# Half-precision copies made a turn earlier, and a new order on VectorE, in a two-layer convolution

**Profile.** The page is one execution under the profiler, slowest core; times in us unless marked ns, Lnnn a source line. Parts: engine busy times, 40 slices in busy tenths (PEclk is TensorE's granted clock), DMA queues, the critical chain, the costliest instruction groups (busy, mean ns, idle before and its releaser), DMA issues.

```text
span 10014.1 us, 436345 instructions
## 1 busy us (share of the span) xinstructions
PE 8753.9 (87%) x161186; PEld 5804.4 (58%) x161186; DVE 8281.7 (83%) x25336; ACT 5476.4 (55%) x13698; POOL 394.9 (4%) x1701
## 2 busy tenths in 40 slices
PE   2989889898898988989899898988989889898898
PEld 1474665746557475564755647466474665746557
DVE  6898888978888888888888878888897888978877
ACT  2474654736547365563745637455474654736547
POOL 2000000000000000000000000000000000000000
PEclk9999999999999999999999999999999999999999
DMA  5344443444434444344444434434344443444433
GB/s 152 104 129 122 106 124 103 129 121 106 125 103 130 118 110 123 105 126 115 116 121 106 125 105 126 123 106 124 104 128 121 107 124 103 129 120 107 124 87 78
DMA packets 743210, 1160.26 MB, mean 116 GB/s; under 512 B 108488, under 2 KB 250616, under 8 KB 742728
## 3 DMA queue, kind: packets, MB, share of 16 engines
q1 hardware_dynamic: 742856, 1155.14, 43.9%
HBM read 877.88 MB, written 276.82 MB: 115 GB/s over the span
## 4 chain that ended last, share of the span: by engine, by line
PE 46%; DVE 28%; issue 13%; ACT 7%; DVEq 2%; DMA 2%; SPq 1%; ACTq 0%; POOL 0%; POOLq 0%
PE tps L432 27%; PE tps L433 9%; DVE yp L781 6%; ACT xparts L620 6%; DVE xparts L969 5%; DVE bst L759 5%; DVE acc L959 3%; DVE acc L958 3%; PE pj L418 3%; PE tps L508 2%; DVE xparts L971 2%; DVE halo L786 2%; PE tps L515 1%; DVE halo L785 1%; PE pf L486 1%
## 5 line engine op out<-in xcount | busy, mean ns | idle before, releaser
L432 PE MATMUL tps<-xs,wc 128*128 128x512 f32 x6144 | 2846.7, 599 | 27.0 <-POOL halo L353 27.0
L508 PE MATMUL tps<-wring,xparts 32*128 32x64 f32 x32768 | 1888.9, 294 | 930.0 <-DVE xparts L971 930.0
L508 PEld LDWEIGHTS tps<-wring,xparts 32*128 32x128 f32 x32768 | 1530.4, 187 | 1318.9 <-DVE xparts L971 965.8
L432 PEld LDWEIGHTS tps<-xs,wc 128*128 128x128 f32 x6144 | 1142.7, 189 | 1601.4 <-issue 1601.3
L591 ACT ACTIVATE yp<-tps 128x256 f32<-128x256 f32 x1024 | 648.7, 634 | 2419.4 <-PE tps L433 2419.4
L661 ACT ACTIVATE tcols<-tps 128x1024 f32<-128x1024 f32 x1024 | 1049.5, 1025 | 1437.1 <-PE tps L515 1437.1
L515 PE MATMUL tps<-wring,xparts 32*128 32x64 f16 x98304 | 1682.1, 190 | 0.0
L515 PEld LDWEIGHTS tps<-wring,xparts 32*128 32x128 f16 x98304 | 1638.3, 103 | 0.1
L969 DVE TENSOR_TENSOR xparts<-acc,xparts 128x512 f16<-128x512 f32 x1024 | 709.1, 692 | 537.0 <-ACT xparts L620 537.0
L433 PE MATMUL tps<-halo,wh 96*128 96x512 f32 x2048 | 1048.2, 592 | 0.0
L857 DVE SCALAR_TENSOR_TENSOR x<-tps,sm,yp 128x256 f32 x1024 | 495.3, 484 | 588.6 <-ACT yp L591 449.8
(11 more groups left out here) (200 smaller groups left out, 12756.7 us busy)
## 6 DMA issues: line engine op xcount, KB each, us to landing
xs<-in_x SPq DMA_DIRECT2D x2048, 256.0 KB, 3.8
out<-halo SPq DMA_DIRECT2D x1024, 256.0 KB
halo<-in_x SPq DMA_DIRECT2D x3072, 64.0 KB, 2.6
wring<-wj_scratch SPq DMA_DIRECT2D x1024, 128.0 KB, 4.3
wj_scratch<-wring SPq DMA_DIRECT2D x64, 128.0 KB, 2.3
x<-in_d_all SPq DMA_DIRECT2D x1, 1152.0 KB
x<-in_e_main SPq DMA_DIRECT2D x1, 576.0 KB
tr<-in_trig SPq DMA_DIRECT2D x1, 256.0 KB
```

What stands on the lines that cost most here:

```text
L432: nc.tensor.matmul(cps[u], wc[:, t], xs[:, u // 2, u % 2, t:t + W], start=t == 0, stop=False)
L508: nc.tensor.matmul(tps[:, o:o + 4 * C], xn[rows, v, sg, p], wplain[rows, u], start=True, stop=False)
```

**Starting point.**

| | before |
|---|---|
| time, median of 3 runs | 10012.8 us |
| the profiled execution: its own time | 10015.87 us |
| its span in the trace | 10014.1 us |
| TensorE matmul busy | 8753.9 us (87%) |
| TensorE weight load busy | 5804.4 us (58%) |
| VectorE busy | 8281.7 us (83%) |
| ScalarE busy | 5476.4 us (55%) |
| mean granted TensorE clock | 0.973 of full speed |

**Task.**

```python
# layer 0: a 3x3 convolution whose kernel is mixed from 3 experts, for each image
pooled = x.mean(axis=(2, 3))
routing = softmax(pooled @ fc_w.T + fc_b, axis=1)
kernels = einsum('bn,noihw->boihw', routing, w_experts)
out = conv(pad(x, 1, mode='reflect'), kernels) + bias
# layer 1: a 3x3 complex convolution in the frequency domain
X = rfftn(x, axes=(-2, -1))
Xr, Xi = real(X), imag(X)
Yr = conv(Xr, wr) - conv(Xi, wi) + b_real
Yi = conv(Xr, wi) + conv(Xi, wr) + b_imag
out = irfftn(complex(Yr, Yi), axes=(-2, -1))

x = x + layer0(group_norm(x))
x = x + layer1(group_norm(x))
```

**Patch.** In turn k ScalarE no longer makes the high parts of strip k+1 between the column copy and the normalising; it makes those of strip k+2 as the last thing of the turn, behind the output copy. The high parts of strip 1 are made once ahead of the loop. On VectorE the unfold of strip k-2 now comes ahead of the subtractions of strip k+1. The operations, their shapes and the buffers stay as they are.

```diff
@@ ScalarE, ahead of the loop
                 nc.scalar.activation(f16[:], ffull, ACT.Copy).then_inc(s["g1_fl"], 1)
+                products_high(b * NS + 1, 1)
@@ ScalarE, mix_turn
                                              ACT.Copy).then_inc(s["t_copied"], 1)
-                        if not (last and u == UN - 1):
-                            products_high(k + 1, 1 - v)
                         if not (last and u >= UN - 2):
                             normalise(k + 2, i + 2, v)
                         if not (isinstance(it, int) and it == 0 and u == 0):
                             keep_output(k - 1, i - 1, 1 - v)
+                        if not (last and u >= UN - 2):
+                            products_high(k + 2, v)
@@ VectorE, mix_turn
+                        if not (first and u < 2):
+                            unfold(k - 2, i - 2, v, (b * (NS // 2) + it * 2 + (u - 2) // 2 + 1) * 16)
                         if not (last and u == UN - 1):
                             products_low(k + 1, 1 - v)
-                        if not (first and u < 2):
-                            unfold(k - 2, i - 2, v, (b * (NS // 2) + it * 2 + (u - 2) // 2 + 1) * 16)
```

**Effect.** New time over old: 0.9492, so faster.

The changed kernel took 9506.27 us, the median of 4 runs (9500.67 to 9514.04), against 10014.42 us for the kernel before, the median of 4 runs of the same session. The ratio is 0.9492, with a 95% interval from 0.9475 to 0.9508: 508 us less. The profiled execution had a span of 9497.3 us, 516.8 us less than the one of before, at the same mean granted TensorE clock, 0.973.

The account below looks back on a forecast made before the run. With the half-precision copies out of the ring, VectorE's own work was to bind at about 4.6 us a turn. Most of its 537.0 us wait goes, a fifth kept: about 430 us less, 9,585 us, range 9,490 to 9,730.

Parts of the forecast that it names:

- a ring through three engines: Mix stage, TensorE, ScalarE and VectorE: said to set the old turn at 5.05 us, with VectorE waiting 0.52 us on average.
- The new limit: Mix stage after the change: VectorE's own work binds at about 4.6 us a turn, with TensorE behind it at 4.19 us.
- The path through ScalarE: Mix stage: copies, column copy, normalising, then VectorE's products, overlapping in part; estimated at 3.9 to 4.4 us, under VectorE's 4.6.
- The side on which it could have been slower: ScalarE's copies ahead of the next column copy: without overlap 5.2 us a turn, 10,170 us; slower by over 0.2%, chance 0.05.
- a fifth: Share of VectorE's 537.0 us wait kept for loop ends, first turns of an image and the last image, leaving about 430 us.

**Why the prediction was right, and which term was off.**

**The main cause.** Before the change each turn of the mix stage was a ring through three engines: TensorE's column matmuls of strip k, ScalarE's copy of them, ScalarE's half-precision copy of the products of strip k+1, VectorE's subtraction, and the column matmuls of strip k+1. It took 5.05 us in three turns of four and 5.23 in the fourth, as the starts of VectorE's subtraction show:
```profile
5460.53 0.69 DVE L969 TENSOR_TENSOR xparts<-acc,xparts 128x512 f16<-128x512 f32 x1 [0.32 <-ACT xparts L620]
...
5465.76 0.69 DVE L969 TENSOR_TENSOR xparts<-acc,xparts 128x512 f16<-128x512 f32 x1 [0.61 <-ACT xparts L620]
...
5470.81 0.69 DVE L969 TENSOR_TENSOR xparts<-acc,xparts 128x512 f16<-128x512 f32 x1 [0.26 <-ACT xparts L620]
...
5475.86 0.69 DVE L969 TENSOR_TENSOR xparts<-acc,xparts 128x512 f16<-128x512 f32 x1 [0.42 <-ACT xparts L620]
...
5480.90 0.69 DVE L969 TENSOR_TENSOR xparts<-acc,xparts 128x512 f16<-128x512 f32 x1 [0.32 <-ACT xparts L620]
```
VectorE, the busiest engine of the mix stage, stood 537.0 us in all ahead of its first subtraction. The change makes the half-precision copies a turn early, and that wait fell to 2.5 us. The time went from 10014.42 to 9506.27 us. That the ring was the limit was shown from two sides: one 0.42 us product instruction less in each of VectorE's turns left the old kernel's time where it was (10017.46 against 10015.73 us; the wait grew to 876.5 us), while the changed kernel became 286 us faster by it (9219.86 us).

**Which half did it.** With the copies moved alone the kernel took 9723.7 us, 292 us less than the 10015.73 us of the kernel before beside it. With VectorE's new order alone it took 10043.2 us, 27 us more, and VectorE still waited 503.9 us for the copies. On top of the moved copies the same order is worth 217 us (9723.7 to 9506.27). It helps there because the copy needs the last turn's products: if the subtraction comes right behind the products, it waits 0.21 us a turn (211.2 us in all) for a copy that begins only 0.52 us after the second cosine product does (4903.13 and 4902.61 in the run with the copies moved alone), and the unfold, 1.4 us of VectorE's time from 4806.46 to 4807.86 in the changed kernel, covers that. So the order is no cause of its own: it pays once the ring is open.

**The new limit.** The prediction named VectorE, at about 4.6 us a turn, with TensorE behind it at 4.19 us. Both held. In the changed kernel VectorE is busy 39.15 of 40 us, and its turns take 4.60 us on average (four turns, 4797.29 to 4815.69). In the last image, where VectorE takes no statistics, TensorE is the limit with 39.80 of 40 us and a turn of 4.12. The path through ScalarE, which the prediction put at 3.9 to 4.4 us, was not measured by itself; it fits into that turn of the last image, so it takes no more than 4.12.

The Trainium skill says in "Perfetto Trace Analysis", section "Optimization Strategy", that one looks for the gaps of the engine in question, finds the semaphore behind them and makes that dependency start sooner; the trace agrees, with a gap of 537.0 us that fell to 2.5.

**The side on which it could have been slower.** The copies now stand ahead of the next column copy on ScalarE, and without overlap that path was priced at 5.2 us a turn and 10,170 us. It did not come. ScalarE begins the first copy at 4810.51 in the changed kernel, while VectorE is still at the sine products (the last one begins at 4810.66), and it waits for VectorE before it (577.9 us) instead of the other way round. Where only the copies were moved, TensorE did wait for the column copy, 603.4 us in all, behind VectorE's longer turn; the kernel was still 292 us faster.

**The term that was mis-sized.** Of the 537.0 us a fifth was kept for other waits, which left 430 us; 508 us were measured. The trace of the changed kernel gives both parts. New waits of VectorE did come, of about the size kept: 23.4 us more for the output copy ahead of the unfold (2.9 to 26.3), 31.1 more for the normalised values ahead of the cosine product (1.1 to 32.2), 44.4 more for TensorE's group means at the start of an image (40.3 to 84.7), and the last 2.5 ahead of the subtraction: 101.4 us. What the sum lacked was the price of a wait beyond its idle time. VectorE's instructions overlap when nothing stands between them: the product at 4810.33 lasts 0.42 us, and the next one starts at 4810.66, 0.09 us before its end. Busy time counts such a stretch once. A wait breaks one such overlap in each turn. VectorE's busy time, with the same 25,336 instructions, fell from 8281.7 to 8207.3 us, 74.4 us or 0.07 a turn. With the copies moved alone, where VectorE still waited 0.21 us in each turn, it stayed at 8284.9 us: the overlap came back with the wait's end and not with the copies' move. 537.0 and 74.4 less 101.4 make 510.0 us, beside 516.8 between the two profiled spans.

On this overlap the Trainium skill ("VectorE: DVE Perf Modes", section "The DRAIN you can't avoid") first says that the next operation waits until the pipeline is empty, and then that one which is not held starts earlier; the trace shows the second, with 0.33 us from start to start of instructions that last 0.42.

The fifth had no working behind it, and that the new waits came to nearly its 107 us is in part luck: 44.4 us of them stand at the start of an image's conv stage, where the prediction did not look for any. The turns themselves would have given a better sum. Before the change four turns took 5.09 us on average (subtractions from 5460.53 to 5480.90), where the prediction took the 5.05 of a single turn; 5.09 less the 4.6 that it forecast is 0.49 us, over 1,024 turns 502 us.

The last image did better than the kept fifth allowed for. It had longer waits to lose, 0.91 and 1.20 us ahead of the subtractions at 9841 and 9846 us of the trace before, and its turn went from 5.05 to 4.12 us (column copies at 9344.80 and 9348.92), where TensorE stopped it.

**What to carry to other kernels.**

When no engine is full and the chain of waits visits several engines in each turn, look for the link that can be made a turn early from data that is already there, and put work that waits for nothing of this turn between its producer and its consumer. Check first that the busiest engine's own work is not the limit: take a little of it out, and if the time does not move while its wait grows by just that much, there is a ring to open. Price a wait by its idle time and also by the overlap of neighbouring instructions that it breaks.

**What the runs showed that was not expected.**

The order of two pieces of work on VectorE cost 27 us alone and gained 217 us beside the other half of the change, so a half that is measured by itself says little of what it is worth in the whole. And a wait of 0.52 us cost about 0.60 us a turn (537.0 and 74.4 us over 1,024), because VectorE's instructions overlap, by 0.09 us at the product above, only when nothing makes them wait.
